# Layer 1 scores in 64x64 bf16 blocks over stacks of q and k parts

### What is the reference?

```python
def _L0_xattn_ref(hidden_states, traces, Wq, Aq, Bq, Wk, Ak, Bk, Wv, Av, Bv, Wo, Ao, Bo):
    H, NH, NKV, HD, R, SCALING = 512, 32, 8, 16, 16, 2.0
    def _lora_linear(x, W, A, B):
        return x @ W + SCALING * (x @ A @ B)
    q = heads(_lora_linear(hidden_states, Wq, Aq, Bq))     # 32 heads of 16
    k = heads(_lora_linear(traces, Wk, Ak, Bk))            # 8 heads, each repeated 4 times
    v = heads(_lora_linear(traces, Wv, Av, Bv))
    attn = softmax(q @ k.T / sqrt(HD)); context = attn @ v
    return hidden_states + _lora_linear(context, Wo, Ao, Bo)

def _chunk_attn(q, k, v, masks, W_in, b_in, W_out, b_out):
    # N = 32, C = 64 channels, T = 512; 8 heads of 8, chunks of 64 along T
    qh, kh, vh = (proj(t, W, b) for ...)                   # (N, 8 chunks, 64, 8, 8)
    scores = jnp.einsum('bnqhd,bnkhd->bnhqk', qh, kh) * scale
    scores = scores + jnp.where(km[:, :, None, None, :] > 0, 0.0, NEG)
    attn = jax.nn.softmax(scores, axis=-1)
    out = jnp.einsum('bnhqk,bnkhd->bnqhd', attn, vh).reshape(N, T, C)
    out = out @ W_out.T + b_out
    return out.transpose(0, 2, 1) * masks

x = _L0_xattn_ref(x, ctx_4096, ...)
out = _chunk_attn(ctx_4096, ctx_4096, ctx_4096, mask, ...) + x
return (out - mean(out)) * rsqrt(var(out) + 1e-5)          # over the last axis
```

### What was edited?

Each of q and k of layer 1 is now split into three bf16 parts (slots low, high, middle) by ScalarE and VectorE, stored to DRAM, and loaded back as a stack: for each batch entry 48 rows of parts (6 blocks of 8 channels, q and k in matching orders), 3 rows of maxima against ones, and 3 rows of ones against the mask. A 64x64 block of one head and one chunk is then one matmul over 54 rows, and both `maxima1` and `scores1` are 16 such matmuls for each unit (a unit is now one entry and two chunks). The masked copies of q and k, the cross products and the fold matrices go away. The maxima are split on GpSimd, transposed, and put into the stack through DRAM; in the first pass these rows are zero. The masked copies of layer 0's k move from ScalarE to GpSimd. Both pairs are projected at the start, and the maxima of pair 1 and of layer 0 for pair 1 are computed in the loop of the scores of pair 0. The order of the loads changes with it.

```diff
...
+SLOTS = 3
+ROWS1 = 2 * SLOTS * HD1
+SPAN1 = ROWS1 + 2 * PARTS
...
-        qm1h = sb("qm1h", [P, NC, 4, CH], F32R)
-        kb1h = sb("kb1h", [P, NC, 4, CH], F32R)
-        qs1 = sb("qs1", [P, 2, H])
-        ks1 = sb("ks1", [P, 2, H])
-        qx1 = sb("qx1", [P, NC, 2, 4, CH], F32R)
-        kx1 = sb("kx1", [P, NC, 4, CH], F32R)
...
+        parts1 = [[sb(f"{name}1_parts_sb{j}", [P, SLOTS, H], BF16) for name in "qk"] for j in range(PAIRS)]
+        q1s = sb("q1_stack", [P, PAIRS, HEADS1, H], BF16)
+        k1s = sb("k1_stack", [P, PAIRS, HEADS1, H], BF16)
...
+            def store_parts1(j, m):
+                sp.wait_ge(dv_low1, 2 * j + m + 1)
+                for n in range(2):
+                    sp.dma_start(parts_dram[j][m][n].rearrange("s p t -> p s t"),
+                                 parts1[j][m][n * S:(n + 1) * S]).then_inc((st_q1, st_k1)[m][j], 16)
+            def stack1(j, m):
+                stack, stored, done = ((q1s, st_q1, ld_q1), (k1s, st_k1, ld_k1))[m]
+                sp.wait_ge(stored[j], 16 * 2)
+                for n in range(2):
+                    rows = parts_dram[j][m][n].rearrange("s (d h) t -> (s d) (h t)", h=HEADS1)
+                    for i, slot in enumerate(((0, 1, 1), (1, 0, 1))[m]):
+                        first = n * S + i * 2 * HD1
+                        sp.dma_start(stack[first:first + 2 * HD1, j].rearrange("p h t -> p (h t)"),
+                                     rows[slot * HD1:(slot + 2) * HD1]).then_inc(done[j], 16)
+            def place_maxima1(j):
+                sp.wait_ge(ac_mt1, j + 1)
+                sp.dma_start(maxima_dram[j].rearrange("b r q -> r b q"),
+                             mT1[:, j].rearrange("r n (a q) -> r (n a) q", a=2)).then_inc(st_m1[j], 16)
+                sp.wait_ge(st_m1[j], 16)
+                for n in range(2):
+                    first = n * S + ROWS1
+                    sp.dma_start(q1s[first:first + PARTS, j].rearrange("p (a m) t -> p a (m t)", a=2),
+                                 maxima_dram[j, 2 * n:2 * n + 2].rearrange("a (k r) q -> k a (r q)", k=PARTS)
+                                 ).then_inc(ld_m1[j], 16)
...
+            store_parts1(0, 0)
+            store_parts1(0, 1)
+            load_rows1()
+            load_masked()
+            stack1(0, 0)
+            stack1(0, 1)
             load_wq(0)
-            sp.wait_ge(st_km, 16 * 2)
-            sp.wait_ge(dv_fold1, 1)
-            for j in range(PAIRS):
-                load_masked(j)
+            sp.dma_start(lora_b_sb[:, 2 * P:2 * P + H], lora_b[:, 2 * P:2 * P + H]).then_inc(ld_bq, 16)
+            sp.dma_start(ident_sb[:], ident).then_inc(ld_ident, 16)
             load_wq(1)
-            sp.dma_start(lora_b_sb[:, 2 * P:2 * P + H], lora_b[:, 2 * P:2 * P + H]).then_inc(ld_bq, 16)
-            for high in (True, False):
-                for m in range(2):
-                    spread_qk1(0, m, high)
+            store_parts1(1, 0)
+            store_parts1(1, 1)
...
+            stack1(1, 0)
+            stack1(1, 1)
             stack(ks0[:].rearrange("p a b t -> p a (b t)"), k0_dram, slice(0, TOKENS), (0, 0, 1), st_k0, ld_k0)
-            sp.dma_start(lora_b_sb[:, 2 * P + H:], lora_b[:, 2 * P + H:]).then_inc(ld_bo, 16)
+            place_maxima1(0)
             sp.wait_ge(ac_q0h, 2)
             sp.dma_start(q0_dram[0], q0h[:].bitcast(F32).rearrange("p b r q -> p (b r q)")).then_inc(st_q0, 16)
             sp.wait_ge(dv_q0l, 2)
             sp.dma_start(q0_dram[1], q0l[:].bitcast(F32).rearrange("p b r q -> p (b r q)")).then_inc(st_q0, 16)
+            sp.dma_start(wo_sb[:], wo).then_inc(ld_wo, 16)
+            sp.dma_start(lora_b_sb[:, 2 * P + H:], lora_b[:, 2 * P + H:]).then_inc(ld_bo, 16)
             stack_q0(0)
-            spread_qk1(1, 0, True)
-            spread_qk1(1, 1, True)
             repeat_maxima0(0)
-            spread_qk1(1, 0, False)
-            spread_qk1(1, 1, False)
             stack_q0(1)
             repeat_maxima0(1)
+            place_maxima1(1)
...
+            def blocks1(bank, stationary, moving, j, u):
+                rows = slice(u % 2 * S, u % 2 * S + SPAN1)
+                for c in range(2):
+                    chunk = slice((u // 2 * 2 + c) * CH, (u // 2 * 2 + c + 1) * CH)
+                    for m in range(4):
+                        for a in range(2):
+                            last = mm(bank[a * S:(a + 1) * S, (c * 4 + m) * CH:(c * 4 + m + 1) * CH],
+                                      stationary[rows, j, a * 4 + m, chunk], moving[rows, j, a * 4 + m, chunk],
+                                      **ONE_MM)
+                return last
...
+                blocks1(SN[unit % 2], q1s, k1s, j, u).then_inc(pe_sn, 1)
...
+                blocks1(ST[unit % 2], k1s, q1s, j, u).then_inc(pe_st, 1)
...
+            for u in range(4):
+                maxima1(0, u)
+            project_q0(0)
+            for u in range(4, NC):
+                maxima1(0, u)
+            project_q0(1)
+            for u in range(UNITS0):
+                maxima0(0, u)
+                if u == 1:
+                    turn_maxima1(0, PV[0])
+            for g in range(NC // 2):
+                for u in (2 * g, 2 * g + 1):
+                    scores1(0, u)
+                for u in (2 * g, 2 * g + 1):
+                    maxima1(1, u)
+                maxima0(1, g)
+                if g == 1:
+                    pe.wait_ge(ac_v0, 8)
                     turn_maxima0(0)
+                if g:
+                    for u in (2 * g - 2, 2 * g - 1):
+                        values1(0, u)
 
             for u in range(2 * UNITS0):
                 scores0(u // UNITS0, u % UNITS0)
-                if u < 4:
-                    maxima1(1, 2 * u)
-                    maxima1(1, 2 * u + 1)
-                if u == 0:
-                    values1(0, NC - 1)
+                if u < 2:
+                    values1(0, NC - 2 + u)
+                if u == 2:
+                    pe.wait_ge(ac_v1, 8)
+                    turn_maxima0(1)
                 if u in (3, 4):
                     values0(0, u - 3)
-                if u == 1:
-                    turn_maxima0(1)
-                if u == 6:
-                    pe.wait_ge(dv_mx, SN1_UNITS[1] + NC - 1)
+                if u == 5:
+                    pe.wait_ge(dv_mx, sn0(1, UNITS0 - 1) + 1)
                     turn_maxima1(1, SN[1])
-                    project_v1(1, SN[0])
...
+            def high1(j, m):
+                act.wait_ge(pe_qk1, 2 * j + m + 1)
+                f(parts1[j][m][:, 1], QK1[j][m][:], ACT.Identity, bias=b1_sb[:, m:m + 1]).then_inc(ac_high1, 1)
+            def middle1(j, m):
+                act.wait_ge(dv_rest1, 2 * j + m + 1)
+                f(parts1[j][m][:, 2], rest1[m][:], ACT.Copy).then_inc(ac_mid1, 1)
...
+            def mask_k0(j):
+                pool.wait_ge(ac_k0h, 1)
+                shape = [P, 2, NKV, S]
+                g.tensor_tensor(kb0h[j], k0h[:, 2 * j:2 * j + 2].bitcast(F32).unsqueeze(2).to_broadcast(shape),
+                                sel0_sb.unsqueeze(1).unsqueeze(3).to_broadcast(shape), ALU.mult).then_inc(po_kb0, 1)
+            def split_max1(j):
+                pool.wait_ge(dv_mx, sn1(j, NC - 1) + 1)
+                m, p, r = m1[:, j], [m1p[:, j, :, k] for k in range(PARTS)], [m1r[:, j, :, k] for k in range(2)]
+                g.tensor_scalar(m, m, NEG, None, ALU.max).then_inc(po_p1, 1)
+                pool.wait_ge(po_p1, 6 * j + 1)
+                split3(pool, g, m, p, r, po_p1, 6 * j + 1)
...
             low_part_x()
+            mask_k0(0)
+            blank_v1(1)
+            pool.wait_ge(po_v1b, 10)
             low_wq(g, pool, 1, po_wql)
-            cross1(0, 0)
-            cross1(0, 1)
+            mask_k0(1)
+            split_max1(0)
             pool.wait_ge(ld_k0, 16 * 3)
             split_max0(0)
             for a in range(4):
                 set_out(kx0[0:SROWS, a], ks0[:, a], selg_sb, N, S, po_kx0)
-            mask_k1()
+            split_max1(1)
             split_max0(1)
             low_wo(slice(0, 2))
-            cross1(1, 0)
-            cross1(1, 1)
             low_wo(slice(2, REP))
             low_o0(0)
...
+            def rest_part1(j, m):
+                dve.wait_ge(ac_high1, 2 * j + m + 1)
                 if j:
-                    dve.wait_ge(ld_q1, j * 64)
-                    dve.wait_ge(ld_k1, j * 64)
-                for m, (hi, lo) in enumerate(((q1h, q1l), (k1h, k1l))):
-                    dve.wait_ge(ac_qk1h, j * 2 + m + 1)
-                    v.scalar_tensor_tensor(out=lo[:], in0=PR[m][:], scalar=b1_sb[:, m:m + 1],
-                                           in1=hi[:].bitcast(F32), op0=ALU.add,
-                                           op1=ALU.subtract).then_inc(dv_qk1l, 1)
-            def mask_k1(j, group, blocks=range(4)):
-                chunks = slice(group * 4, group * 4 + 4)
-                dve.wait_ge(ac_qk1h, 2 * j + 2)
-                if j:
```

(143 more changed lines are left out.)

371 lines of the change are left out of this document (124 added, 247 removed).

### What did one profiled run look like?

How to read it: one execution, slowest core, us unless ns; L and a number is a source line. 1 busy time by engine, 2 the same in 40 slices (tenths; PEclk the granted TensorE clock), 3 DMA queues, 4 the chain that set the end, 5 groups by cost and what they waited for, 6 DMA issues and landing times.

```text
span 96.3 us, 2128 instructions; the slowest of 8 cores (93.6 to 96.3 us)
## 1 busy us (share of the span) xinstructions
PE 75.4 (78%) x808; PEld 58.2 (60%) x808; DVE 68.3 (71%) x118; ACT 51.3 (53%) x115; POOL 56.3 (58%) x63
## 2 busy tenths in 40 slices
PE   5994596199979932999987995708999999999800
PEld 5943395175969801787765762308756787779700
DVE  0248144059959996978996779999999739797560
ACT  6029457943959321878985880703673463713330
POOL 7827000720699999239928999999432004467820
PEclk9999999957999999999999999975589999999996
DMA  1999996999999950557947889900000000000023
GB/s 48 186 271 254 315 329 206 304 235 261 280 210 237 196 224 2 220 151 180 220 120 173 214 163 170 273 11 0 0 0 0 7 0 7 0 0 0 0 104 114
DMA packets 7801, 13.68 MB, mean 142 GB/s; under 512 B 982, under 2 KB 3670, under 8 KB 7658
## 3 DMA queue, kind: packets, MB, share of 16 engines
q1 hardware_dynamic: 7648, 13.43, 52.4%
q10 hardware_dynamic: 144, 0.13, 0.4%
HBM read 9.31 MB, written 1.85 MB: 116 GB/s over the span
## 4 chain that ended last, share of the span: by engine, by line
PE 36%; DVE 28%; DMA 19%; issue 7%; POOL 3%; ACT 2%; SPq 2%; POOLq 1%; DVEq 0%; ACTq 0%
DMA fold_sb<-in_fold 7%; PE st L594 6%; DMA qs<-qs 5%; DVE m L1194 5%; DMA fold_sb<-masked_rows 4%; PE sn L542 4%; DVE m1r L345 4%; PE pv L618 4%; PE st L598 3%; PE sn L546 3%; PE st L595 3%; DVE m1p L343 3%; DMA xT_sb<-in_mask 3%; DVE m1r L341 2%; DVE wo_sb L1259 2%
## 5 line engine op out<-in xcount | busy, mean ns | idle before, releaser
L887 ACT ACTIVATE wq_sb<-st 128x512 f32<-128x512 f32 x20 | 11.9, 597 | 12.2 <-PE st L598 6.6
L1194 DVE TENSOR_REDUCE m<-sn 128x8 f32<-128x512 f32 x16 | 10.5, 687 | 8.1 <-PE sn L546 8.1
L1019 POOL TENSOR_TENSOR qx<-qs,consts_sb 128x1024 fp32r<-128x1024 f32 x8 | 15.4, 1949 | 0.0
L1019 POOL TENSOR_TENSOR kx<-ks,consts_sb 128x512 fp32r<-128x512 f32 (+1 forms) x12 | 12.3, 1046 | 0.0
L542 PE MATMUL sn<-kb1h,qm1h 128*128 128x256 f32 x32 | 8.3, 347 | 3.0 <-DMA fold_sb<-masked_rows 2.9
L594 PE MATMUL st<-qm1h,kb1h 128*128 128x256 f32 x32 | 10.0, 335 | 0.0
L595 PE MATMUL st<-qx,kx 128*128 128x256 f32 x32 | 8.5, 288 | 0.0
L542 PEld LDWEIGHTS sn<-kb1h,qm1h 128*128 128x128 f32 x32 | 5.4, 211 | 4.6 <-DMA fold_sb<-masked_rows 3.1
L1072 POOL TENSOR_TENSOR o0l<-o,o0h 128x512 fp32r<-128x512 f32 x2 | 2.6, 1282 | 9.4 <-ACT o0h L902 9.4
L594 PEld LDWEIGHTS st<-qm1h,kb1h 128*128 128x128 f32 x32 | 6.3, 197 | 2.6 <-ACT wq_sb L887 1.1
L1026 POOL TENSOR_TENSOR qx<-xT_sb,qx 128x1024 fp32r<-128x1024 f32 x1 | 2.4, 2356 | 8.5 <-ACT qx L845 8.5
(11 more groups left out here) (208 smaller groups left out, 212.4 us busy)
## 6 DMA issues: line engine op xcount, KB each, us to landing
qs<-q_parts SPq DMA_DIRECT2D x6, 256.0 KB, 5.3
wq_sb<-in_wq SPq DMA_DIRECT2D x2, 512.0 KB, 7.7
wo_sb<-in_wo SPq DMA_DIRECT2D x1, 1024.0 KB, 9.1
cn_sb<-in_cn SPq DMA_DIRECT2D x2, 256.0 KB, 3.6
cT_sb<-in_cT SPq DMA_DIRECT2D x1, 512.0 KB, 7.0
wkv_sb<-in_wkv SPq DMA_DIRECT2D x1, 512.0 KB, 7.8
fold_sb<-in_fold SPq DMA_DIRECT2D x1, 512.0 KB, 6.8
xT_sb<-in_xT SPq DMA_DIRECT2D x1, 512.0 KB, 8.0
```

What stands on the lines that cost most here:

```text
L887: f(pT[unit % RING], ST[unit % 2][:], ACT.Exp, scale=scale).then_inc(ac_ex, 1)
L1019: g.tensor_tensor(dst, src.unsqueeze(2).to_broadcast(shape), sel.unsqueeze(1).unsqueeze(3).to_broadcast(shape), ALU.mult).then_inc(done, 1)
L1194: v.tensor_reduce(m1[:, c // 4, (c % 4) * 8:(c % 4) * 8 + 8], SN[unit % 2][:].rearrange("p (m t) -> p m t", t=CH), AX_X, ALU.max).then_inc ...
```

### How long did it take before?

| what | value |
|---|---|
| measured time, median of 2 runs | 98.05 us (97.83 to 98.27) |
| profiled execution, its own time | 98.08 us |
| its span on the slowest core (the cores: 93.6 to 96.3 us) | 96.3 us |
| busy: PE, DVE, POOL, ACT | 75.4, 68.3, 56.3, 51.3 us |
| DMA moved | 13.68 MB, mean 142 GB/s |
| granted clock, mean over the cores' range | 0.917 to 0.953 |
| splitting the maxima of pair 1 on DVE, five steps in the chain | 58.57 to 65.32 us |
| two successive chunks of scores of pair 1 start | 74.19 and 75.45 us |
| VectorE reduction of 128x512 to 128x8, mean | 687 ns |
| ScalarE exponential of 128x512, mean | 597 ns |

### What did the forecast say?

The prediction took the kernel to be bound early by data (DMA engines busy 99%) and later by DVE (14.46 of 15.00 us). Its terms, +6 - 9 - 3.5 = -6.5 us, gave 91.5 us, range 87.5 to 98.

### Faster or slower?

Run time went up by 33.7%.

The changed kernel takes 131.12 us (median of 11 runs, 130.55 to 133.99) against 98.81 us for the kernel before beside it (10 runs, 97.41 to 100.16). The ratio is 1.337 with a 95% interval of 1.329 to 1.346. The profiled execution took 130.45 us; its slowest core spans 128.7 us.

The account below looks back on a forecast made before the run.

Parts of the forecast that it names:

- Start of the first maxima: Layer 1, head of the kernel: operands' round trip through DRAM at 245 GB/s moves the start from 18.84 to near 27 us.
- First scores: First pair: after maxima, GpSimd, transposition and another round trip, scores start about 44.5 us instead of 38.68, 6 us lost.
- Middle part: First score loop and layer 0 units: less DVE work, second pair's scores begin near 65 us instead of 68, 9 us saved.
- Last loop: Second pair's eight chunks: from 1.26 us apart to 0.8 us each, 3.5 us saved.
- The forecast's own slow case: Stacks loaded only at 33 us, layer 0's q another 4 us late, ScalarE pacing last chunks: about 101 us.

### Why was the prediction wrong?

- **Forecast and outcome.** 91.5 us was forecast against 98.05, with 87.5 to 98 as range; it took 131.1 us, 32.3 more than the kernel before beside it. The main cause of the slowdown is that q, k and the maxima of layer 1 now reach TensorE by round trips through DRAM, which everything behind them waits for: 22.1 of the 32.4 us between the two spans lie before the first scores, which start at 60.8 instead of 38.7 us. Of this the placing of the maxima is shown by itself: without it the kernel took 122.0 us. The round trip of q and k could only be made cheaper, not left out. The second cause follows from these waits: TensorE idles from 56.7 to 60.8 us for the placing of the first maxima, its granted clock falls from 1.00 to 0.50, and it stays there until 113 us.
- **Start of the first maxima, forecast near 27 us, was 37.1.** The sum took 5.1 MB over a bandwidth of 245 GB/s. Neither held: by 37.1 us the engines had moved 7.0 MB, 189 GB/s on average, as other transfers ran among those of the stacks, and from 22 to 38 us they moved 178 GB/s with no pause. With the 16 rows of each load spread over every third partition, and nothing else changed, a packet of 8 KB fell from 964 to 635 ns and the kernel took 127.4 us. Without the loads of 3 and 6 partitions, 0.39 MB, the last packets of the stacks no longer ran three at a time but sixteen, the first maxima started at 31.3 us and the kernel took 125.1 us. The step that failed is the price of a transfer by its bytes alone.
- **First scores, forecast at 44.5 us, were at 60.8.** The order of the forecast was right (stacks, maxima, round trip), but each step was later: q's weights, queued behind the stacks, landed at 38 us, and the placing of the maxima, put at about 5 us, took 5.3. It was named for the first pair only, and not for the second, where it takes 5.6 us. With both left out the kernel took 122.0 us, the most that any single edit gave. Moving q's weights first gave 127.9 us.
- **Middle part, forecast 9 us shorter, was 10.4 longer** (39.6 us from the first scores of pair 0 to those of pair 1, before 29.2). The maxima did leave the layer 0 part and the splitting did leave VectorE. But the low-rank part of Wo is loaded behind a queue that waits for the maxima, and ScalarE stands 8.9 us for it: the prediction had named this load only as a delay of 4 us for layer 0's q, in the slower case. Loading it earlier gave 127.4 us. The clock is granted at 0.50 from 62 to 100 us; how much of the rest goes with it, no run separates.
- **Last loop, forecast 3.5 us shorter, hardly changed** (13.5 us, before 13.8). Here the mechanism was right, and undersized: at full clock the loop takes 8.2 us, 5.6 less than before. The forecast of 0.43 us for sixteen blocks was high: 0.37 us at full clock and 0.56 at half, and with the value products 0.73 and 1.14 us a unit, against the 1.26 of before and the 0.8 forecast. What failed is the silent assumption that the clock stays at the level it had. With sixty matmuls of zeros in each of the two waits for the maxima, the last loop ran at full clock and the kernel took 126.2 us.
- **The forecast's own slow case**, late loads, ended at 101 us. Its kind was right, its size far off: it allowed 33 us for the stacks, which came at 37.1, and nothing for the clock.
- **What the parts sum to.** Alone, the early load of Wo gave 3.7 us, leaving out the loads of few rows 6.0, spreading the stack rows 3.7, q's weights first 3.2, no placing of the maxima 9.1 and the added matmuls 4.9: 30.6 in all. That this is close to the loss is chance, as together they gave only 19.8, to 111.4 us. They are not independent: the added matmuls are free only where a wait is, and without them, the other five kept, the kernel took 111.5 us. Open is how the last 12 us split: the stacks' own round trip was not taken out, since without it there is no operand.

### What carries over to other kernels?

Fewer and cheaper instructions do not pay for an operand that arrives later: before moving data through DRAM in the head of a kernel, count its transfers, the partitions that each one reaches, and what else stands behind it in the same queue. A load into few or into adjacent partitions is not priced by its bytes; writing the same sixteen rows to every third partition instead of adjacent ones made packets 1.5 times as fast here. And a change that makes TensorE wait may be charged again in the stages behind, where the lower clock takes back what smaller products save (the last loop took 13.5 us here, before 13.8, and 8.2 at full clock): look at the granted clock of each stretch before crediting them.

### What did the runs show of the hardware?

- A packet of 8 KB took 964 ns when sixteen went to 16 adjacent partitions, 635 ns to every third one. A packet of 16 KB, into single rows of the stack, took a median of 1.79 us.
- A load on every third partition took the issuing queue 0.57 us instead of 0.42.
- A unit of sixteen 54x64 blocks, moving 64 columns, costs 0.37 us at full clock and 0.56 us at half. These blocks and the products between them kept the clock at 1.00 through a loop of 8.2 us that was entered high; the same products in the kernel after, entered low and as uninterrupted, took 13.5 us at 0.53. In the run with added matmuls of zeros, which compute nothing, the granted clock was 0.50 from 95 to 97 us, when they began, 0.60 from 97 to 99 us and 1.00 after that. The Trainium skill, TensorE: Matmul & The Clock Gate, section "Part 1: The HAM clock gate", has a monitor of the engine's activity set the clock; the trace agrees in that these matmuls were enough to raise it.
- Sixty such matmuls of 128x128, started at the low level, took 5.2 us in a wait that was there anyway, and the loop behind them was 5.3 us shorter. Where no wait was left for them, they took 5.9 us and the loop was 5.7 us shorter: no gain.
- Without the loads of 3 and 6 partitions, 8 KB packets of the stacks ran sixteen at a time to the end; with them, they ran six and fewer at a time from 29 us on, and three at a time from 31 to 34.5 us.
